# Order of TensorE's work within an attention batch: projections in one run, weighted sum and gather behind them, transposes last

**Profiler page.** The page is one execution under the profiler, slowest core; times in us unless marked ns, Lnnn a source line. Parts: engine busy times, 40 slices in busy tenths (PEclk is TensorE's granted clock), DMA queues, the critical chain, the costliest instruction groups (busy, mean ns, idle before and its releaser), DMA issues. The chain is left out here.

```text
span 705.4 us, 17868 instructions
## 1 busy us (share of the span) xinstructions
PE 626.2 (89%) x6488; PEld 522.6 (74%) x6488; DVE 469.4 (67%) x1094; ACT 345.1 (49%) x751; POOL 334.8 (47%) x476
## 2 busy tenths in 40 slices
PE   4999999989999999999998689897439999997587
PEld 2787888877888888888887568776317888885565
DVE  3585776876768776777776355354476988776464
ACT  2565777765777756666665136444103333332121
POOL 2454688956788755667762111100033333330772
PEclk9999999999999999999999889999558999999799
DMA  7834366975657893221200951304473334442785
GB/s 206 177 86 101 112 221 184 242 207 158 205 196 211 219 226 100 63 59 35 62 2 2 380 216 37 113 30 164 155 259 99 133 134 135 135 135 98 202 250 145
DMA packets 57588, 103.92 MB, mean 147 GB/s; under 512 B 5760, under 2 KB 40512, under 8 KB 56480
## 3 DMA queue, kind: packets, MB, share of 16 engines
q1 hardware_dynamic: 53072, 89.28, 41.1%
q0 software_dynamic: 4432, 13.50, 7.0%
HBM read 71.51 MB, written 31.26 MB: 146 GB/s over the span
## 5 line engine op out<-in xcount | busy, mean ns | idle before, releaser
L621 ACT ACTIVATE Pm<-Pm,nm 128x257 f32<-128x257 f32 x256 | 116.6, 507 | 93.8 <-DVE nm L515 93.8
L510 DVE TENSOR_SCALAR Pm<-scores 128x514 f32<-128x514 f32 x128 | 87.9, 687 | 70.4 <-PE scores L711 70.4
L515 DVE TENSOR_REDUCE nm<-Pm 128x2 f32<-128x514 f32 x128 | 88.2, 689 | 4.4
L740 PEld LDWEIGHTS bank<-Vs,PT 128*64 128x64 f32 x2048 | 65.0, 138 | 26.2 <-issue 26.2
L692 PE MATMUL bank<-hA,wH 128*128 128x258 f32 x256 | 84.1, 329 | 0.0
L722 PE MATMUL bank<-cst,Pm 128*128 128x128 f32 x512 | 77.8, 275 | 6.1 <-ACT kT L599 6.0
L418 POOL TENSOR_TENSOR Mb<-Os,rc 128x128 f32<-128x128 f32 x64 | 26.0, 406 | 106.5 <-DVE rc L535 105.7
L699 PE MATMUL bank<-wH,hA 128*128 128x256 f32 x256 | 75.5, 306 | 0.0
L1401 POOL DMA_INDIRECT Xg<-y_d,inv x39 | 37.1, 951 | 78.8 <-PE scores L1575 71.4
L740 PE MATMUL bank<-Vs,PT 128*64 128x33 f32 x2048 | 72.0, 224 | 1.7 <-DVE OT L539 1.4
L692 PE MATMUL bank<-hA,wL 128*128 128x258 f32 x256 | 72.1, 282 | 0.0
(11 more groups left out here) (233 smaller groups left out, 1452.2 us busy)
## 6 DMA issues: line engine op xcount, KB each, us to landing
w_d<-whl SPq DMA_DIRECT2D x16, 1024.0 KB, 6.6
W<-w_d SPq DMA_DIRECT2D x8, 2048.0 KB, 12.9
g_d<-gg SPq DMA_DIRECT2D x39, 256.0 KB, 2.4
cx<-in_ctxT SPq DMA_DIRECT2D x32, 258.0 KB, 2.9
cx<-in_ctxT SPq DMA_DIRECT2D x64, 129.0 KB, 3.3
wst<-in_W1T SPq DMA_DIRECT2D x16, 512.0 KB, 6.7
Vt<-vx_d SPq DMA_DIRECT2D x8, 528.0 KB, 9.2
bb<-in_b SPq DMA_DIRECT2D x8, 512.0 KB, 7.5
```

The lines of the kernel that those rows point to most:

```text
L510: v.tensor_scalar(Pm[:, i % 2, 2 * p:2 * p + 2, :], S4[:, 2 * p:2 * p + 2, 0:NK], -CLAMP, CLAMP, ALU.max, ALU.min).then_inc(s_cl, 1)
L515: v.tensor_reduce(nm[:, i % 2, 2 * p:2 * p + 2], Pm[:, i % 2, 2 * p:2 * p + 2, :], AX.X, ALU.max, negate=True).then_inc(s_nm, 1)
L621: a.activation(Pm[:, i % 2, g, :], Pm[:, i % 2, g, :], ACT.Exp, bias=nm[:, i % 2, g:g + 1]).then_inc(s_ex, 1)
L740: mm = t.matmul(pO[r, VC * g:VC * g + VC], PT[:, i % 2, p, 2 * gg + c, r], Vs[:, i % 4, c, 4 * h + g, :], start=first, stop=(c == 1), skip ...
```

**Starting point.**

| what | value |
|---|---|
| time, median of 3 runs (lowest to highest) | 710.08 us (709.37 to 710.77) |
| profiled execution: its own time / its span | 707.9 us / 705.4 us |
| mean granted TensorE clock | 0.949 of full speed |
| busy over the span: PE, VectorE, ScalarE, GpSimd | 89%, 67%, 49%, 47% |
| busy from 200 to 300 us (amid the attention loop): PE, VectorE, ScalarE, GpSimd | 98.95, 73.23, 66.42, 68.37 us |
| granted clock from 200 to 300 us | 1.00 |

**Computes.**

```python
q = (query @ Wq + bq).reshape(B, Nq, H, D).transpose(0, 2, 1, 3)
k = (key_value @ Wk + bk).reshape(B, Nkv, H, D).transpose(0, 2, 1, 3)
v = (key_value @ Wv + bv).reshape(B, Nkv, H, D).transpose(0, 2, 1, 3)
attn = jnp.einsum('bhqd,bhkd->bhqk', q, k) * scale
attn = jnp.clip(attn, -CLAMP, CLAMP)
attn = jax.nn.softmax(attn, axis=-1)
x = jnp.einsum('bhqk,bhkd->bqhd', attn, v).reshape(B, Nq, Cq)
return x @ Wo + bo
...
x = x + xattn(layernorm(x), ctx_768, ...)
x = x + attn(layernorm(x), ...)
x = x + ffn(layernorm(x), ...)
```

**Patch.** Per iteration TensorE now does scores, both key projections, the value projection, weighted sum, gather, then both transposes. The turn of the banks follows that order. VectorE and ScalarE evacuate the transposes at the beginning of the following iteration, and ScalarE takes the key evacuations ahead of the exponentials; the evacuation of a query chunk (`qchunk`) moves to the next iteration.

```diff
         for i in range(-1, T + 1):
-            for p in range(2):
-                if i + 1 < T:
-                    uses += [(("k", i + 1, p), s_ke, 2 * (i + 1) + p + 1)]
-                if 1 <= i:
-                    uses += [(("p", i - 1, p), s_pte[p], i)]
             if i + 1 < T:
+                uses += [(("k", i + 1, p), s_ke, 2 * (i + 1) + p + 1) for p in range(2)]
                 uses += [(("v", i + 1), s_ve, i + 2)]
+            if 1 <= i:
+                uses += [(("p", i - 1, p), s_pte[p], i) for p in range(2)]
...
                 for i in range(T + 3):
+                    if 2 <= i < T + 2:
+                        ptevac(i - 2)
                     if i < T:
                         for p in range(2):
                             clip(i, p)
...
                         otevac(i - 3)
-                    if 1 <= i <= T:
-                        ptevac(i - 1)
...
-                for i in range(-1, T + 1):
+                for i in range(-1, T + 2):
+                    if 2 <= i:
+                        ptevac(i - 2)
+                    if i in (7, 23, 39):
+                        qchunk(i // 16 + 1)
+                    if i + 1 < T:
+                        kevac(i + 1, 0)
+                        kevac(i + 1, 1)
                     if 0 <= i < T:
                         exps(i, 0)
                         exps(i, 1)
                     if i + 1 < T:
-                        kevac(i + 1, 0)
-                    if 1 <= i:
-                        ptevac(i - 1)
-                    if i + 1 < T:
-                        kevac(i + 1, 1)
+                        vevac(i + 1)
                     if 0 <= i < T:
                         exps(i, 2)
                         exps(i, 3)
-                    if i + 1 < T:
-                        vevac(i + 1)
-                    if 0 <= i < 48 and i % 16 == 6:
-                        qchunk(i // 16 + 1)
...
                     if 0 <= i < T:
                         scores(i)
+                    if i + 1 < T:
+                        for p in range(2):
+                            kproj(i + 1, p)
+                        vproj(i + 1)
                     if 2 <= i < T + 2:
                         mm = weigh(i - 2)
                     if i >= 3:
                         mm = gather(i - 3)
                     if i >= 2:
                         mm.then_inc(s_o, 1)
-                    for p in range(2):
-                        if i + 1 < T:
-                            kproj(i + 1, p)
-                        if 1 <= i <= T:
+                    if 1 <= i <= T:
+                        for p in range(2):
                             transp(i - 1, p)
-                    if i + 1 < T:
-                        vproj(i + 1)
```

**Effect.** The kernel now needs 4.6% more time.

| what | before | after |
|---|---|---|
| time, median of 10 runs each (lowest to highest) | 709.51 us (706.28 to 711.68) | 741.58 us (739.31 to 743.81) |
| ratio to before, 95% interval | | 1.0458 (1.0436 to 1.0481) |
| profiled execution: own time / span | 707.9 / 705.4 us | 742.69 / 740.9 us |
| PE busy from 200 to 300 us | 98.95 us | 91.97 us |
| granted clock over the span | 0.949 | 0.938 |

The account below looks back on a forecast made before the run. TensorE was taken to bound the attention loop. Waits for GpSimd's split, 14 x 0.68 + 16 x 0.9 = 24 us, with query turns and loop ends about cancelling, gave 733 us, range 720 to 743; chance of slower 0.88.

Parts of the forecast that it names:

- TensorE bounds the loop and the other engines have slack: Attention loop: TensorE busy 98.95 of 100 us, one batch every 5.37 us; GpSimd, VectorE and ScalarE have slack per batch.
- The sum's end moves to about 4.5 us after the scores, the split ends 2.36 us behind it, and the projection waits about 1.0 us: Even batches: GpSimd's split ends near 6.85 us, TensorE's next key projection arrives at 5.8, so waits about 1.0 us.
- Fewer entries from full-precision work into the projections save 0.2 us: TensorE, each batch: three entries become one, giving 5.15 us if nothing else waits, 13 us over 64 batches.
- Two batches take 11.4 us, +0.68 for a pair, +0.9 with the whl split, in 30 pairs: Attention loop: two batches take 11.4 us against 10.74; 14 pairs at +0.68 and 16 at +0.9 sum to 24 us.
- The extra for the whl split: In 16 pairs GpSimd also does the 2.36 us whl split, reaching the normalisation 0.2 us later: +0.9 instead of +0.68.
- The query turns about cancel what the ends gain: Bank waits around the three query turns were to about cancel the 1 us gained at the loop's ends.
- The strongest rival: Follow-up rival: TensorE's new order or bank waits cost the time themselves; with the split step first, time stays near 741 us.

**Why the prediction was right about the loss, and what it left out.**

It forecast 733 us (720 to 743); 741.58 us was measured, near the upper end. The main cause of the loss is the one it named: a wait of TensorE, on every second batch, for GpSimd's last split step of the context, which stands in program order behind the normalisation and so behind the weighted sum that the change made late. In the trace this wait is 24.1 us in 27 waits. With the split step issued ahead of the normalisation, and no longer waiting for it by a semaphore, the changed kernel took 721.7 us, 20 of the 32 us back, and the wait was down to 4.9 us; the same edit in the unchanged kernel did nothing (707.63 against 709.06 us). With the normalisation behind all splits it took 718.98 us and TensorE no longer waited for the split. With the weighted sum and gather alone moved late in the unchanged kernel, the wait for the split came too, 51.7 us in 27 waits, in a kernel of 840.87 us that had a second wait as large. In what follows the *whl split* is another GpSimd step, 2.4 us for the expert weights on every second batch of a stretch, and a *query turn* is one of three places where the loop also projects the next chunk of queries.

- *TensorE bounds the loop and the other engines have slack.* Right for the kernel before. But the slack that counted is not in the busy shares: GpSimd was busy 68 of 100 us, and its split had 1.44 us to spare, as the prediction read. The change used that up.
- *The sum's end moves to about 4.5 us after the scores, the split ends 2.36 us behind it, and the projection waits about 1.0 us.* Right: 4.52 us, 2.34 us (339.08 to 341.42), and a wait of 0.89 us. The Trainium skill says in "Perfetto Trace Analysis", section "Tensor Engine Instruction (MATMUL, LD_WEIGHTS)", that ScalarE, VectorE and GpSimd are strict FIFO. By that rule a late operand holds back all that is issued behind it. The split is no clean case, as the kernel made it wait for the normalisation by a semaphore as well, and the edit that was worth 20 us removed both. The trace agrees in the step that has no such semaphore: with the fourth split step issued first, GpSimd waited 3.46 us for the operand of a normalisation, and the whl split started only behind it (249.20), though its own operand had been ready since 242.10.
- *Fewer entries from full-precision work into the projections save 0.2 us, so a waitless batch takes 5.15 us.* The step that failed, in its sum. The saving itself is there: the twenty projections went from 2.76 us to 2.58 us, and with only one entry taken away from the kernel before a batch took 5.28 instead of 5.37 us and the kernel 702.98 us. What was left out is that the eight transposes cost more in their new place, 1.03 us between gather and scores against 0.79 us between the projections (0.35 and 0.44 in the two halves of the kernel before). A waitless batch became 5.43 us, 0.06 slower than before rather than 0.2 faster.
- *Two batches take 11.4 us, +0.68 for a pair, +0.9 with the whl split, in 30 pairs.* About 11.78 us was measured for both kinds (329.79 to 341.57 in the one), +1.04 over 10.74, and 27 pairs waited. Of the 0.38 above the first figure 0.27 is the term above, in the batch without the wait; the rest is 0.02 and 0.04 at the two steps of the other batch and 0.05 of rounding in the sum. The extra for the whl split did not come: the waits are 0.88 to 0.90 us with it and without. Its 16 x 0.22 = 3.5 us made up by luck for a part of what the term above had left out.
- *The query turns about cancel what the ends gain.* Wrong. In the profiled executions the three batches around the second turn took 28.99 us, before 23.65. VectorE's evacuation of the transposes now stands behind `xnorm` and `bias_rows` in its order, the normalisation of the next queries and the preparation of bias rows, where it had stood ahead of them; TensorE waited 2.05 us for it, and the granted clock was 0.54 from 150 to 160 us. The batch behind each of the three turns took 6.29 to 6.32 us, before 5.40 or 5.41: there the same evacuation stands behind that of the query projection, and TensorE waits 0.82 us.

The account of the attention loop, from the first scores to the last, by the two traces: 387.8 us against 356.5, so 31.3 more. The waits for the split make 24.1, the second turn 4.5 besides the wait for the split in it, the batches behind the three turns 2.7, and TensorE's own 0.05 us per batch 2.4; the first three batches give 2.1 back and the other two turns 0.2. Outside the loop the two profiled executions differ by 4.2 us more, 1.2 ahead of it and 3.0 behind. The wait for the split is shown by the runs, the waits at and behind the turns by the traces alone. No run put the evacuation ahead of the extra work again.

The strongest rival, that TensorE's new order or its bank waits cost the time, is left with the 9.6 us that remain when GpSimd's chain is out of the way (718.98 against 709.35 us). The profiled executions of that kernel and the one before differ by more, 12.6 us in the span. In the loop it is 6.6: 6.0 in the second turn's three batches, 2.7 behind the turns, 1.5 in the other batches, less 2.1 in the first three and 1.4 in the other turns. Behind the last scores it is 5.7, and there the granted clock was 0.74 over the first 20 us, against 0.98 before. What of the new order costs these 5.7 us, or whether they come in every execution, no run shows.

**What to carry to other kernels.**

When work moves later on the engine that bounds a loop, follow what its end releases through the *program order* of the other engines up to what the bounding engine needs in return, and compare the margins in us, not the busy shares. A long step that doesn't need the late operand belongs ahead of the one that does. Moving consumer and producer together hides one wait and may open another, so price the whole order; and count what an operation costs in its new place, not only the entry it saves in the old one. Look, too, at the few iterations in which an engine has extra work: an evacuation that is put off to the next iteration lands behind it.

**What the runs showed of the hardware that was not expected.**

- Eight full-precision transposes take 0.79 us between projections and 1.03 us between the gather and the scores. Most of the difference is behind the last of them: it starts 0.20 us before the scores' first matmul, and by an estimate from the rows about 0.03 us before the first projection's (the last three start at 304.30 and then 0.11 us apart, the projection at 304.55). In the kernel before, too, the scores start 0.20 us behind the last projection matmul (210.90 to 211.10). The weight load of the scores shows idle time before it where that of a projection shows none. From TensorE's weight loads in the kernel after, and in the kernel with the transposes together:

```profile
339.99 0.23 PEld L708 LDWEIGHTS scores<-kT,QF 32*64 32x64 f32 x16 [0.17 <-issue]
```

```profile
304.52 0.19 PEld L697 LDWEIGHTS bank<-wH,hA 128*128 128x128 f32 x1
```

The Trainium skill, "TensorE: Matmul & The Clock Gate", section "Step-by-step: what each phase is for", says that the engine pulls weight loads ahead of matmuls in flight where the rows of the array don't conflict or the load goes to the background buffer. The projection's row fits that, as its load starts 0.03 us before its matmul; the scores' load does not start before theirs. Why it isn't pulled ahead no run here shows.

- One wait of 4.77 us at the second query turn, in the kernel with the normalisation behind all splits, cost more than itself: in the 7 us behind it TensorE ran at a granted clock of 0.50, the lower level (1.2 GHz). In the kernel before, TensorE's wait in the same turn was 3.02 us, and the clock stayed at 1.00 from 130 to 160 us.
